# Rows that carry the residual and the shared expert's result through both routed experts

## The edit

- A row in both tables is now 260 floats: the two f16 halves of the normed token (128), the residual (128) and four words of indices and weights. Before, it was 136 floats in `first_rows` and 264 in `second_rows`. The shared expert's result is added to the residual in the row ahead of its dispatch, so `dispatch` waits for `ffn_out` of its tile. Both phases add their weighted result to that part of the row.
- The last scatter writes `result` by token. The table `rows_by_token`, its read back, the final additions and the 16 stores are gone, and so are the stores of the `nobody` indices.
- Eight shared tiles instead of six have the f32 second linear, and the order of the shared work on TensorE, ScalarE and VectorE is rearranged around them.
- TensorE's loop over four routed tiles at a time is written out; the expert numbers are read into registers six at a time.
- In the routed phases ScalarE makes the first of the two casts of each tile, and VectorE does the weighted sums of both phases.

```diff
-WHOLE = 6
+WHOLE = 8
+GROUP = 6
...
-TAIL = 8
-PADS = E + SPARE
-AW = D + TAIL
-BW = AW + D
-AT, W1ST, W2ND, WHO = range(D, D + 4)
+TAIL = 4
+RW = 2 * D + TAIL
+YW = D + TAIL
+AT, WHO, W1ST, W2ND = range(2 * D, RW)
+PB = 16
...
-        xres = sb("xres", BLK * D)
+        store = sb("store", 12544)
         region1 = sb("region1", 16384)
         region2 = sb("region2", 16384)
-        misc = sb("misc", HB * AW)
+        xres = store[:, 128:128 + BLK * D]
+        misc = store[:, HB * RW:]
...
-        pay1 = misc[:, 0:HB * AW]
-        pay = [pay0, pay1]
-        yload = [region1[:, 9216 + u * T:9216 + (u + 1) * T] for u in range(RING8)]
-        payh = [p_.bitcast(f16) for p_ in pay]
-        rows_b = [misc[:, u * RB * BW:(u + 1) * RB * BW] for u in range(RING8)]
-        y_rows = [misc[:, u * RB * AW:(u + 1) * RB * AW] for u in range(RING8)]
+        pay = [region1[:, 9216:9216 + PB * RW], misc[:, 0:PB * RW], store[:, 0:PB * RW], store[:, PB * RW:HB * RW]]
+        rows_b = [store[:, u * RB * RW:(u + 1) * RB * RW] for u in range(RING8)]
+        y_rows = [store[:, RING8 * RB * RW + u * RB * YW:RING8 * RB * RW + (u + 1) * RB * YW] for u in range(RING8)]
...
-        ys = nc.dram_tensor("rows_by_token", (TOK, D), f32, kind="Internal").ap()
...
+        def rows_of_tile(t):
+            return pay[t * BT // PB].rearrange("p (b n) -> p b n", n=RW)[:, t * BT % PB:t * BT % PB + BT, :]
+
+        def residual(t):
+            return rows_of_tile(t)[:, :, D:2 * D]
...
-                sp.dma_start(rows_b[r].rearrange("p (j n) -> p j n", j=RB)[:, :, 0:AW],
-                             rows_of(xs, i, slice(0, AW)).rearrange("(j p) n -> p j n", p=P)).then_inc(rows_loaded[r], 16)
+                sp.dma_start(rows_b[r].rearrange("p (j n) -> p j n", j=RB),
+                             rows_of(xs, i, slice(0, RW)).rearrange("(j p) n -> p j n", p=P)).then_inc(rows_loaded[r], 16)
...
-            for n in range(PADS):
-                first = E * RCAP + (n - E) * TR if n >= E else row_at(trash_at, E + n)
-                sp.dma_start(xs2[ds(first, TR), WHO:WHO + 2].bitcast(i32).rearrange("(j p) n -> p j n", p=P),
-                             nobody[:, 2 * n * RB:2 * (n + 1) * RB].rearrange("p (j n) -> p j n", j=RB)).then_inc(trash_stored, 16)
-            sp.wait_ge(trash_stored, 16 * (2 * SPARE + 2 * E + PADS))
...
-            for t in range(NT):
-                if t >= RING8:
-                    sp.wait_ge(combined, t - RING8 + 1)
-                sp.dma_start(yload[t % RING8].rearrange("p (b d) -> p b d", b=BT),
-                             ys[t * T:(t + 1) * T, :].rearrange("(b p) d -> p b d", p=P)).then_inc(y_loaded[t % RING8], 16)
-            sp.wait_ge(stored, 16 * NT)
...
             def dispatch(s, n):
                 blk = s * HB + n
+                if n % BT == 0:
+                    pool.wait_ge(ffn_out, blk // BT + 1 + RING)
                 pool.indirect_dma_start(xs, bass.IndirectOffsetOnAxis(idx[:, blk:blk + 1], 0),
-                                        pay[s][:, n * AW:(n + 1) * AW], None).then_inc(dispatched[s], 16)
+                                        pay[blk // PB][:, blk % PB * RW:(blk % PB + 1) * RW], None).then_inc(dispatched[s], 16)
 
             def pass_on(i):
                 u = i % RING8
                 pool.wait_ge(y_out, i + 1 + RING4)
                 for j in range(RB):
-                    row = rows_b[u][:, j * BW:(j + 1) * BW]
+                    row = rows_b[u][:, j * RW:(j + 1) * RW]
                     pool.indirect_dma_start(xs2, bass.IndirectOffsetOnAxis(row[:, AT:AT + 1].bitcast(i32), 0),
                                             row, None,
                                             bounds_check=E * RCAP - 1, oob_is_err=False).then_inc(passed_on[u], 16)
 
-            def add_up(i):
+            def give_back(i):
                 u = i % RING8
                 pool.wait_ge(y_out, TILES + i + 1 + RING4)
                 for j in range(RB):
-                    row = y_rows[u][:, j * AW:(j + 1) * AW]
-                    pool.indirect_dma_start(ys, bass.IndirectOffsetOnAxis(row[:, WHO - D:WHO - D + 1].bitcast(i32), 0),
-                                            row[:, TAIL:AW], None,
+                    row = y_rows[u][:, j * YW:(j + 1) * YW]
+                    pool.indirect_dma_start(out, bass.IndirectOffsetOnAxis(row[:, WHO - D:WHO - D + 1].bitcast(i32), 0),
+                                            row[:, 0:D], None,
...
+            def high_first(ph, i, u, r):
+                g = ph * TILES + i
+                wait_alone(act, gelu_done, NSH + FC * (g + 1) + 2, act_tick)
+                wait_alone(act, down_done, NT + g - 1, act_tick)
+                nc.scalar.activation(hb_hi[r % RING4][:, 0:2 * TR], h32[:, 2 * T * u:2 * T * u + 2 * TR], ACT.Copy).then_inc(hi_a, 1)
+
+            def act_tile(ph, i, r):
+
+                gelu_routed(ph, i, r % 2, r, (0, 1))
+                gelu_routed(ph, i, r % 2, r, (2,))
+                high_first(ph, i, r % 2, r)
+                gelu_routed(ph, i, r % 2, r, (3,))
...
-                tt(tile, tile, bank[u][:, :], ALU.add).then_inc(x2_done, 1)
+                if t >= NT - 2:
+                    v.wait_ge(x2_done, t + RING)
+                tt(residual(t), four(xres[:, t * T:(t + 1) * T]), four(bank[u][:, :]), ALU.add).then_inc(x2_done, 1)
...
-                stt(tile, bank[b_][:, :], 1.0 / WSCALE, tile, ALU.mult, ALU.add).then_inc(ffn_out, 1)
+                stt(residual(t), four(bank[b_][:, :]), 1.0 / WSCALE, residual(t), ALU.mult, ALU.add).then_inc(ffn_out, 1)
...
-            shared_out(4, 3)
+                if t - HT in (2, 6):
+                    shared_out(4, 3 + (t - HT) // 6)
             logits_out(NT - 1)
             choose(1)
+            shared_out(4, 5)
             weigh(1)
-            shared_out(4, 4)
             take_ranks(1)
+            shared_out(4, 6)
             bases(1)
             place(1)
-            shared_out(4, 5)
+            shared_out(4, 7)
...
+            def low(g, r, n):
...
                 tt(hb_lo[r % RING4][:, w], h32[:, 2 * T * (r % 2) + w.start:2 * T * (r % 2) + w.stop], hb_hi[r % RING4][:, w],
                    ALU.subtract).then_inc(lo_done, 2)
...
-            def sum_out(i, r, turn):
-                g = TILES + i
-                v.wait_ge(rows_loaded[r], 16 * (len(range(r, TILES, RING8)) + turn + 1))
-                v.wait_ge(down_done, NT + g + 1 + RING)
-                row = y_rows[r].rearrange("p (j n) -> p j n", j=RB)
+            def low_first(g, r):
+                v.wait_ge(hi_a, g + 1)
+                low(g, r, 0)
+
+            def cut_second(g, r):
+                w = slice(2 * TR, FC * TR)
+                v.wait_ge(down_done, NT + g - 1)
+                v.wait_ge(gelu_done, NSH + FC * (g + 2))
+                nc.vector.tensor_copy(hb_hi[r % RING4][:, w], h32[:, 2 * T * (r % 2) + w.start:2 * T * (r % 2) + w.stop]).then_inc(hi_r, 1)
+                v.wait_ge(hi_r, g + 1)
+                low(g, r, 1)
+
+            def weighted_sum(ph, i, r, turn):
+                v.wait_ge(rows_loaded[r], 16 * (ph * len(range(r, TILES, RING8)) + turn + 1))
+                v.wait_ge(down_done, NT + ph * TILES + i + 1 + RING)
+                row = (rows_b, y_rows)[ph][r].rearrange("p (j n) -> p j n", j=RB)
+                at, weight = ((D, W1ST), (0, W2ND - D))[ph]
                 for j in range(RB):
-                    y = row[:, j, TAIL:AW]
-                    ins = stt(y, bank[4 + r % RING4][:, j * D:(j + 1) * D], row[:, j, W2ND - D:W2ND - D + 1], y, ALU.mult, ALU.add)
+                    y = row[:, j, at:at + D]
+                    ins = stt(y, bank[4 + r % RING4][:, j * D:(j + 1) * D], row[:, j, weight:weight + 1], y, ALU.mult, ALU.add)
                 ins.then_inc(y_out, 1)
 
             def cut_tile(ph, i, r, out_turn):
                 g = ph * TILES + i
-                cut_high(g, r, 0)
-                cut_low(g, r, 0)
-                if ph == 1 and out_turn is not None:
-                    sum_out(i - 3, (r - 3) % RING8, out_turn)
-                cut_high(g, r, 1)
-                cut_low(g, r, 1)
+                if out_turn is not None:
+                    weighted_sum(ph, i - 3, (r - 3) % RING8, out_turn)
+                low_first(g, r)
+                cut_second(g, r)
...
-            for i in range(TILES - 3, TILES):
-                sum_out(i, i % RING8, i // RING8)
-            for t in range(NT):
-                tile = xres[:, t * T:(t + 1) * T]
-                v.wait_ge(y_loaded[t % RING8], 16 * (t // RING8 + 1))
-                tt(tile, tile, yload[t % RING8], ALU.add).then_inc(combined, 1)
+                for i in range(TILES - 3, TILES):
+                    weighted_sum(ph, i, i % RING8, i // RING8)
...
+            experts = [[pe.alloc_register(f"expert{k}{n}") for n in range(GROUP)] for k in range(2)]
+
+            def fetch(k):
+                pe.load(experts[k % 2], tile_e[0:1, k * GROUP:(k + 1) * GROUP])
```

(145 more changed lines are left out.)

63 lines of the change are left out of this document (20 added, 43 removed).

## What the kernel has to compute

```python
def ffn(x):                                   # 8192 tokens, D 128, F 512, 8 experts, 2 per token
    shared = gelu(x @ W1s + b1s) @ W2s + b2s
    rw = softmax(x @ Wr)
    topw, topi = top_k(rw, 2)
    topw = topw / sum(topw)
    mask = sum(one_hot(topi, 8) * topw[..., None], axis=-2)
    h = gelu(einsum('bsd,edf->bsef', x, W1p) + b1p)
    priv = einsum('bsef,efd->bsed', h, W2p) + b2p
    return shared + einsum('bsed,bse->bsd', priv, mask)

x = x + gnn(layernorm(x), adj)                # dense graph product, two linears, two batch norms
x = x + ffn(layernorm(x))
```

## Baseline

| stretch, us | TensorE busy | VectorE busy | ScalarE busy | GpSimd busy | granted clock | what runs |
|---|---|---|---|---|---|---|
| 260 to 300 | 33.54 | 33.60 | 26.10 | 8.76 | 0.96 | rows, router, shared tiles |
| 300 to 340 | 35.08 | 31.52 | 26.18 | 30.86 | 1.00 | the same, first half's dispatch |
| 340 to 380 | 33.97 | 26.05 | 28.42 | 29.27 | 0.91 | shared tiles, second half's dispatch |
| 395 to 500 | 95.17 | 75.02 | 67.16 | 62.11 | 1.00 | phase one |
| 515 to 520 | 0.00 | 0.00 | 0.62 | 3.87 | 0.91 | between the phases |
| 520 to 525 | 0.00 | 0.00 | 0.00 | 1.06 | 0.50 | the same |
| 525 to 530 | 4.11 | 1.38 | 1.68 | 0.00 | 0.56 | phase two begins |
| 570 to 620 | 45.66 | 42.79 | 23.96 | 35.39 | 1.00 | phase two |
| 655 to 670 | 0.67 | 2.00 | 0.00 | 6.58 | 0.64 | last scatters, first loads |
| 670 to 693 | 0.00 | 9.69 | 0.00 | 0.00 | 0.50 | read back, add, store |

### One profiled run, no edit

The page is one execution under the profiler, slowest core; times in us unless marked ns, Lnnn a source line. Parts: engine busy times, 40 slices in busy tenths (PEclk is TensorE's granted clock), DMA queues, the critical chain, the costliest instruction groups (busy, mean ns, idle before and its releaser), DMA issues.

```text
span 693.0 us, 17476 instructions
## 1 busy us (share of the span) xinstructions
PE 531.0 (77%) x4961; PEld 378.7 (55%) x4962; DVE 501.1 (72%) x1117; ACT 341.4 (49%) x692; POOL 347.5 (50%) x301
## 2 busy tenths in 40 slices
PE   5849669997465647888699898998975989989800
PEld 3524224443122436574477787887863878878700
DVE  3977888764697987978856677676643788898723
ACT  4612222433695547475568566666653454444300
POOL 4425898000573330277875056566570576776720
PEclk9979879999798659999989999999997999999955
DMA  7921133403400000011262466665623654545159
GB/s 269 312 103 61 61 122 128 159 0 106 181 0 0 0 2 2 12 56 56 89 195 53 95 162 159 154 160 147 158 73 79 126 123 113 125 119 124 48 173 312
DMA packets 120268, 76.57 MB, mean 110 GB/s; under 512 B 53849, under 2 KB 111634, under 8 KB 120226
## 3 DMA queue, kind: packets, MB, share of 16 engines
q1 hardware_dynamic: 103490, 54.58, 29.8%
q0 software_dynamic: 8288, 17.33, 7.9%
q10 hardware_dynamic: 8448, 4.20, 2.0%
HBM read 33.44 MB, written 35.20 MB: 99 GB/s over the span
## 4 chain that ended last, share of the span: by engine, by line
PE 41%; issue 18%; DVE 9%; ACT 5%; DMA 5%; POOL 4%; ACTq 1%; SPq 0%; POOLq 0%; DVEq 0%
PE bank L1255 12%; PE bank L1256 12%; PE bank L1257 11%; DMA region<-rows_by_token 3%; PE bank L1392 2%; POOL misc L515 2%; DVE st L956 2%; ACT region L721 1%; DVE xres L951 1%; ACT region L671 1%; PE bank L1468 1%; PE bank L1355 1%; DMA region<-second_rows 1%; POOL rows_by_token L546 1%; ACT region L681 1%
## 5 line engine op out<-in xcount | busy, mean ns | idle before, releaser
L1255 PE MATMUL bank<-region 128*128 (+3 forms) x1288 | 306.5, 261 | 43.3 <-issue 12.9
L1256 PE MATMUL bank<-region 128*128 (+3 forms) x1288 | 310.0, 261 | 0.0
L1257 PE MATMUL bank<-region 128*128 (+3 forms) x1288 | 308.7, 259 | 0.0
L721 ACT ACTIVATE region<-bank,vec 128x256 f32<-128x256 f32 x312 | 127.1, 479 | 120.2 <-PE bank L1257 108.3
L1255 PEld LDWEIGHTS bank<-region 128*128 128x128 f16 (+1 forms) x1288 | 127.3, 99 | 79.8 <-issue 51.3
L1257 PEld LDWEIGHTS bank<-region 128*128 128x128 f16 (+1 forms) x1288 | 127.8, 99 | 29.3 <-issue 4.0
L1256 PEld LDWEIGHTS bank<-region 128*128 128x128 f16 (+1 forms) x1288 | 127.3, 99 | 28.2 <-issue 3.2
L1207 DVE TENSOR_TENSOR region<-region 128x512 f16<-128x512 f32 x156 | 108.0, 692 | 16.6 <-DVE region L1202 0.5
L546 POOL DMA_INDIRECT rows_by_token<-misc x78 | 87.6, 1122 | 54.5 <-DVE misc L1217 31.3
L537 POOL DMA_INDIRECT second_rows<-misc x78 | 77.7, 996 | 66.8 <-ACT misc L731 44.1
L1202 DVE CAST region<-region 128x512 f16<-128x512 f32 x156 | 72.6, 465 | 53.3 <-ACT region L721 52.0
(11 more groups left out here) (206 smaller groups left out, 826.5 us busy)
## 6 DMA issues: line engine op xcount, KB each, us to landing
misc<-first_rows SPq DMA_DIRECT2D x39, 136.0 KB
misc<-second_rows SPq DMA_DIRECT2D x39, 136.0 KB
weights_cut<-wprep SPq DMA_DIRECT2D x9, 512.0 KB, 3.0
region<-weights_cut SPq DMA_DIRECT2D x1, 4608.0 KB, 14.5
region<-in_adj SPq DMA_DIRECT2D x8, 512.0 KB, 7.4
xres<-in_x SPq DMA_DIRECT2D x8, 512.0 KB, 7.9
region<-rows_by_token SPq DMA_DIRECT2D x16, 256.0 KB, 7.1
result<-xres ACTq DMA_DIRECT2D x16, 256.0 KB, 6.1
```

Of the source, the lines that this page charges most:

```text
L721: nc.scalar.activation(h32[:, 2 * T * u + c * TR:2 * T * u + (c + 1) * TR], bank[2 * u + pair][:, c % 2 * TR:(c % 2 + 1) * TR], ACT.Gelu, ...
L1255: mm(o, lh, rh, start=start, stop=False)
L1256: mm(o, lh, rl, start=False, stop=False)
L1257: return mm(o, ll, rh, start=False, stop=stop)
```

## On the chip

Change in run time: -3.4%.

The kernel takes 671.75 us after the change, the median of 4 runs (671.49 to 672.72), against 696.23 us before in the same comparison. The ratio is 0.9655, with a 95% interval of 0.9624 to 0.9686: 3.45% faster. The profiled execution has a span of 669.8 us, 23.2 us less than before.

What follows compares the result with a forecast made beforehand. TensorE was taken to bound the two routed phases, with the shared tiles bounding the time before them and a serial tail behind. The terms summed as 694.8 - 27 - 19 + 16 + 1 = 666 us, range 649 to 681.

Steps and rivals of the forecast that it cites:

- The tail: After the last scatter's landing: read back, additions and stores nearly all go once the scatter writes the result, about -27 us.
- The written-out code: TensorE's routed loop: an issue gap of 1.09 us once every four tiles, some 19 gaps or 21 us, counted as -19 us.
- a cost of the longer code: Routed phases: longer code must be fetched, allowed for within the loop's -19 us without a size of its own.
- The split of casts between ScalarE and VectorE: Phase two: VectorE's work a tile falls from 3.0 to 2.5 us, ScalarE's stays near 2.5, TensorE's 2.9 stays the bound.
- The dispatch: Before phase one: rows wait for their shared result, so TensorE stands still about 13 us; +16 us with the restart.
- the first half's last tile: Dispatch: this tile is finished only after the second routing, which delays the scatters; no size of its own.
- The restart at half clock: Start of phase one: TensorE restarts at half clock after standing still, about 3 us more, within the dispatch's +16.
- The strongest way to the other side: Dispatch wholly serial costs 30 us, wide rows and instruction fetches slow both phases 0.3 us a tile: about 720 us; slower 0.03.
- two more f32 tiles: Shared tiles: two more f32 tiles cost TensorE about 2 us, partly in idle time, counted as +1 us.

## Looking back

### Why the prediction was right, and where its terms were off

**The main cause.** The kernel is 24.5 us faster by the medians, and the main cause is that the serial tail is gone: the last scatter writes the result, so nothing is read back, added or stored. With the read back and the stores put in again the changed kernel took 693.74 us instead of 671.75, 22.0 us more, and could not be told from the kernel before (ratio 0.9984, interval 0.9963 to 1.0005). A second gain of 16.6 us, from TensorE's written-out code, was mostly spent on a new cost of 13.2 us or a little more: the writing of the rows into the first table, the dispatch, now waits for the shared expert, and TensorE stands idle before the routed tiles.

**The tail, predicted at -27 us, measured -22 to -23.** The mechanism was right and the size was off. The step that failed was to count all time behind the last scatter's landing as won. In the traces the stretch from TensorE's last matmul to the end fell from 37.5 to 14.3 us, by 23.2. Some 6.7 us pass between the last scatter's landing and the end of the span with nothing recorded. Two further stores with waits, put behind SyncE's last wait, left the time at 671.44 us, so those microseconds run beside SyncE from the last scatter on; which engine they belong to was not shown. Before the change the read back covered them.

**The written-out code, predicted at -19 us, measured -16.6 as an experiment and about -16.5 in the traces.** I had read an issue gap of 1.09 us once every four tiles from the chain, 19 times over both phases. With TensorE's loop alone put back the kernel took 688.38 us, and its matmul counts fell to those of the kernel before (950 in 80 us of phase two, against 947 before and 1034 with the change). By these counts four tiles take 3.20 x 4 us with the loop and 2.94 x 4 us without, 1.04 us less, the size of the gap. Over 31 whole tiles in the middle of phase two it is 0.9 us. The written-out code has gaps too, of 0.3 to 1.1 us once in six tiles, as often as it reads expert numbers; that the reading makes them was not tested. The Trainium skill, "Advanced Engine Details and Errata", section "Control Flow Timing", gives a branch about 51 ns and a compare-and-branch about 108 ns; the gap in this trace is ten times that, and a turn of the loop also holds the reads and moves of the experts' registers, which no run here takes apart. I had also feared a cost of the longer code; none is seen, since the period of a tile fell in both phases (3.20 to 2.98 us and 3.19 to 2.96), but nothing measured it alone.

**The split of casts between ScalarE and VectorE, predicted to free VectorE, measured as nothing.** I had said that TensorE is the bound and the others have room. With both casts on VectorE the time was 670.19 us, no worse than 671.75 with the casts split, and TensorE made 1033 matmuls in 80 us of phase two against 1034. VectorE had slack, though little: with both casts it was busy for 2.64 of the 2.94 us of a tile. With TensorE's loop put back under the new split the matmul counts were those of the kernel before under the old one, so there too the split was hidden. (ScalarE's work in phase two did not stay near 2.5 us, as I had written; four gelus of 0.479 us are 1.9 us, to which the change adds a cast.)

**The dispatch, predicted at +16 us (13 of idle time and 3 for the restart behind it), measured at +13.2 and +2.0.** The reason was right in its main part: a row can't leave before its shared result is in it, the scatters of 0.96 us and 0.30 us between them are serial on GpSimd, and they end about 8 us after the shared tiles (399.4 against 391.3 us in the trace). TensorE then stood still for 13.2 us. A kernel that leaves the shared result out, and so need not wait for it, took 658.55 us, 13.2 less, and TensorE went from the last shared tile to the first routed one without a wait. The detail was off. I had blamed the first half's last tile. In the trace the queue stands still twice more behind that, for 6.1 us before the scatters of tile 8, the first of the second half, and for 7.4 us before those of tile 9, whose shared result VectorE delivers only after making the tables and cutting the bias. The two stops are 13.5 us together, about the time that TensorE stood still; the 28 scatters from 361.9 us on then run without a stop. Whether moving the tables would help was not tried.

**The restart at half clock, predicted at about +3 us, measured at 2.0.** The prediction named no row for its 3 us. The granted clock is 0.50 in the first 3.5 us of phase one, after TensorE had been idle for 13.2 us, and 1.00 in the same place of the kernel without that idle time. The Trainium skill, "TensorE: Matmul & The Clock Gate", section "What's actually happening", says that the array runs at 1.2 GHz when idle and at 2.4 GHz when busy; the trace agrees, with matmuls of 256 columns starting 0.21 us apart after the idle time and 0.11 us apart later. Its price is read from the start of the 39th matmul of phase one, 7.16 us after the first with the change and 5.14 us without the idle time. The kernel without the wait kept this lead of 2.0 us through 28 of the 39 tiles and then lost most of it, where TensorE waited 1.10 us for a transposed load that took 6.65 us; so its 13.2 us less are those of the idle time and little else. Why the load was late stays open.

**The strongest way to the other side,** a dispatch that costs 30 us and wide rows that slow both phases by 0.3 us a tile, did not come. The DMA share of phase one rose from 0.64 to 0.97, and the period of its tiles still went from 3.20 to 2.98 us, 0.02 us more than in phase two.

The errors do not cancel; most of them lie on the same side. By the traces the tail gave 3.8 us less than predicted and the routed phases 2.5 less, and the shared tiles end 1.9 us later where 1 was allowed; only the restart, 1 us cheaper, and 0.6 us less between the phases go the other way. Together that is 6 us, and 671.75 us is 6 us above the 666 that were predicted. What the new order of the shared work and its two more f32 tiles cost was not measured alone.

### What to carry to other kernels

A serial pass over the whole output at the end can be worth more than any tuning of the loops; carrying the terms in the rows that are moved anyway removes it, but it ties the moving to the engine that makes the terms, so look for what stands before that engine's result in its own queue. When a tail is removed, ask what it had covered. An issue gap in the chain once per turn of a loop is a price that can be read off and multiplied. Moving work between two engines that both wait for a third was worth nothing here.

### What the runs showed of the hardware

From the start of the last indirect scatter on GpSimd to the end of the span it took 8.8 us, in five kernels that end with such a scatter (8.77 to 8.86), whether SyncE had finished or had two more stores to send; a landing of about 2.1 us explains only the first part.

Scatters of 128 rows followed each other on GpSimd at mostly 0.96 us each with 0.30 us between them, with rows of 136 floats before the change and of 260 floats after it.

A DMA share of 0.97 at 207 GB/s over 50 us went with tiles of 2.98 us, against 2.96 in phase two at a share of 0.71. It was not always free: in the kernel without the shared result, at a share of 0.99 and 217 GB/s over 20 us, one transposed load took 6.65 us, where one at the start of phase two took 2.62 us before the change, and TensorE waited 1.10 us for it.
